# Set-up of a scan-and-FFN kernel: TensorE spreads the scales, the transfers and the low parts of the coupling come in another order

**Trace summary.** The page is one execution under the profiler, slowest core; times in us unless marked ns, Lnnn a source line. Parts: engine busy times, 40 slices in busy tenths (PEclk is TensorE's granted clock), DMA queues, the critical chain, the costliest instruction groups (busy, mean ns, idle before and its releaser), DMA issues.

```text
span 1506.8 us, 90757 instructions
## 1 busy us (share of the span) xinstructions
PE 1413.9 (94%) x36992; PEld 1395.7 (93%) x36992; DVE 1450.1 (96%) x11277; ACT 718.9 (48%) x4836; POOL 12.2 (1%) x38
## 2 busy tenths in 40 slices
PE   0277999999999999999999999999999999999998
PEld 0166999999999999999999999999999999999998
DVE  6999999999999999999999999999999999999991
ACT  2144454545454554545454555545445455544541
POOL 0000000000000000000000000000000000000000
PEclk9999999999999999999999999999999999999999
DMA  9500000000000000000000000000000000000000
GB/s 250 135 7 3 15 8 7 4 25 4 21 8 22 7 4 25 4 22 7 22 8 4 25 4 23 6 21 7 5 25 4 25 4 22 7 4 25 4 21 22
DMA packets 13524, 32.70 MB, mean 22 GB/s; under 512 B 1712, under 2 KB 6064, under 8 KB 12976
## 3 DMA queue, kind: packets, MB, share of 16 engines
q1 hardware_dynamic: 13104, 26.89, 6.8%
HBM read 22.69 MB, written 4.19 MB: 18 GB/s over the span
## 4 chain that ended last, share of the span: by engine, by line
PE 87%; DVE 8%; issue 0%; ACT 0%; POOLq 0%; DVEq 0%; POOL 0%; ACTq 0%
PE scan_ps L520 51%; PE gu_ps L297 22%; PE y_ps L309 14%; DVE th L592 1%; DVE q_stage L630 1%; DVE with_q L586 1%; DVE q_sq L596 1%; DVE scan_ps L604 1%; DVE q_stage L628 1%; DVE q_cub L599 1%; DVE p_part L586 1%; DVE with_p L586 0%; DVE q_raw L630 0%; DVE q_raw L628 0%; DVE p_state L708 0%
## 5 line engine op out<-in xcount | busy, mean ns | idle before, releaser
L520 PE MATMUL scan_ps<-th,wscan 128*128 128x32 f16 (+1 forms) x32768 | 1005.9, 175 | 86.8 <-ACT th L558 86.3
L520 PEld LDWEIGHTS scan_ps<-th,wscan 128*128 128x128 f16 x32768 | 923.7, 96 | 104.4 <-ACT th L558 94.5
L558 ACT ACTIVATE th<-q_stage 128x16 f16<-128x16 f32 x1536 | 318.9, 208 | 525.0 <-DVE q_stage L628 525.0
L297 PE MATMUL gu_ps<-hist,wffn 128*128 128x128 f32 x2816 | 503.3, 284 | 0.0
L297 PEld LDWEIGHTS gu_ps<-hist,wffn 128*128 128x128 f32 x2816 | 393.9, 192 | 0.0
L592 DVE TENSOR_TENSOR th<-t,th 128x16 f16<-128x16 f32 x2048 | 357.0, 174 | 0.6 <-ACT t L560 0.2
L309 PE MATMUL y_ps<-wffn,h 128*128 128x128 f32 x1408 | 323.6, 313 | 0.0
L560 ACT ACTIVATE t<-q_stage 128x16 f32<-128x16 f32 x1536 | 306.1, 199 | 0.0
L309 PEld LDWEIGHTS y_ps<-wffn,h 128*128 128x128 f32 x1408 | 209.5, 189 | 0.4 <-DVE h L325 0.4
L558 ACT ACTIVATE th<-q_raw 128x16 f16<-128x16 f32 x512 | 106.2, 207 | 213.0 <-DVE q_raw L628 175.2
L375 ACT ACTIVATE sum_r<-dr,constant 128x64 f32<-128x64 f32 x528 | 174.2, 333 | 7.4 <-DMA dr<-drive 7.4
(11 more groups left out here) (33 smaller groups left out, 535.5 us busy)
## 6 DMA issues: line engine op xcount, KB each, us to landing
raw<-packed SPq DMA_DIRECT2D x11, 768.0 KB, 8.6
dr<-drive SPq DMA_DIRECT2D x34, 128.0 KB, 3.2
sc<-scales SPq DMA_DIRECT2D x11, 384.0 KB, 9.0
xres<-x SPq DMA_DIRECT2D x16, 256.0 KB, 3.7
out<-osb SPq DMA_DIRECT2D x16, 256.0 KB, 2.9
coup<-coupling_t SPq DMA_DIRECT2D x1, 1024.0 KB, 14.5
q_raw<-cond_t SPq DMA_DIRECT2D x1, 16.0 KB, 1.9
bias<-bias_t SPq DMA_DIRECT2D x1, 2.0 KB, 1.7
```

Of the source, the lines that this page charges most:

```text
L297: i = nc.tensor.matmul(gu_ps[b][:, half * P:(half + 1) * P], wffn[:, u, j * P:(j + 1) * P], hist[1 - f.parity][:, kt].rearrange("p t b -> ...
L520: i = nc.tensor.matmul(to if both else to[:, 0], wscan[:, w, part, kt, cols], moving if both else moving[:, 0], start=first, stop=last, sk ...
L558: nc.scalar.activation(th[s % 2][:, c, 0, :], q[:, c, :], ACT.Tanh, scale=1.0 / S).then_inc(now.tanh_hi, 1)
```

**Old kernel.**

| what | value |
| --- | --- |
| median of 3 runs | 1509.6 us (1509.55 to 1509.95) |
| profiled execution, its own time | 1508.73 us |
| its span in the profile | 1506.8 us |
| VectorE busy | 1450.1 us, 96% |
| TensorE matmul busy | 1413.9 us, 94% |
| ScalarE busy | 718.9 us, 48% |
| HBM read and written | 22.69 MB and 4.19 MB |
| granted TensorE clock, mean | 0.999 |

**Computes.**

```python
# scan: 256 steps of a four-stage Runge-Kutta integration, batch 8, 512 neurons
def _derivative(q, p, drive, coupling, bias):
    i_couple = jnp.tanh(q) @ coupling.T
    dq = q - q ** 3 / 3.0 - p + drive + i_couple + bias
    dp = EPSILON * (q + ALPHA - BETA * p)
    return (dq, dp)
# FFN on the states of all steps; its weights come as 4-bit words and f16 scales
def _dequant_fp4(packed_i32, scales_f16, group_size):
    w = packed_i32.astype(jnp.uint32)
    shifts = jnp.arange(8, dtype=jnp.uint32) * 4
    nib = w[:, :, None] >> shifts & jnp.uint32(15)
    vals = _FP4_LUT[nib.astype(jnp.int32)].reshape(out_f, in_p * 8)
    s = scales_f16.astype(jnp.float32).T
    return vals * jnp.repeat(s, group_size, axis=1)   # group_size 128
gate_up = jnp.einsum('bsh,oh->bso', x, w_gu)          # x: the states, 8 x 256 x 512
h = jax.nn.silu(gate) * up                            # 1408 wide
y = jnp.einsum('bsi,hi->bsh', h, w_down)
return x_in + y / sqrt(mean(y * y) + EPS)             # x_in is also the drive of the scan
```

**Change tried.** The scales of all units come in one transfer onto one partition (`sc`, 1 x 16896 f16), ahead of all others. For each unit TensorE multiplies a row of ones with that unit's scales, in three f16 matmuls of 512 columns with one contracted row, into three banks of PSUM that the scan uses later; a unit's matmuls wait until VectorE has finished the unit before. VectorE's third operation reads the scales from PSUM in f32 in place of SBUF in f16. There are four word buffers in place of three. The order of the transfers is: scales, words of unit 0, initial state and bias, words of units 1 to 3, drive, words of unit 4, coupling, the other words. VectorE unpacks all 11 units one after the other and makes the low parts of the coupling last.

```diff
-UNPACK_BUFS = 3
+UNPACK_BUFS = 4
...
-        sc = [sb(f"sc{i}", [P, UW], F16) for i in range(UNPACK_BUFS)]
+        sc = sb("sc", [1, UNITS, UW], F16)
+        ones = sb("ones", [1, P], F16)
...
                     sp.dma_start(raw[b][:, :], words.to_broadcast([P // 8, 8, UW])).then_inc(raw_in[b], 16)
-                    sp.dma_start(sc[b][:, :], scales[u:u + 1, :].to_broadcast([P, UW])).then_inc(raw_in[b], 16)
-
+
+                sp.dma_start(sc[0:1, :, :], scales.unsqueeze(0)).then_inc(scales_in, 16)
+                load_unit(0)
                 sp.dma_start(q_raw[:, :, :], cond_t).then_inc(scan_in, 16)
                 sp.dma_start(bias[:, :], bias_t).then_inc(scan_in, 16)
-                load_unit(0)
+                for u in range(1, UNPACK_BUFS):
+                    load_unit(u)
                 for half in range(2):
                     sp.dma_start(dr[:, half * HS:(half + 1) * HS], drive[half]).then_inc(loaded, 16)
-                load_unit(1)
-                load_unit(2)
+                load_unit(UNPACK_BUFS)
                 sp.dma_start(coup[:, :, :], coupling_t).then_inc(coup_in, 16)
-                for u in range(3, UNITS):
+                for u in range(UNPACK_BUFS + 1, UNITS):
                     load_unit(u)
                 sp.wait_ge(loaded, 32)
 
+            @block.tensor
+            def _(pe):
+
+                pe.wait_ge(ones_set, 1)
+                pe.wait_ge(scales_in, 16)
+                for u in range(UNITS):
+                    if u:
+                        pe.wait_ge(dq_w32, u)
+                    for n in range(UW // 512):
+                        cols = slice(n * 512, (n + 1) * 512)
+                        nc.tensor.matmul(scan_ps[:, cols], ones[0:1, :], sc[0:1, u, cols],
+                                         start=True, stop=True).then_inc(scales_wide, 1)
+
             @block.gpsimd
             def _(pool):
+                nc.gpsimd.memset(ones[0:1, :], 1.0).then_inc(ones_set, 1)
...
-                    dve.wait_ge(raw_in[b], 32 * (u // UNPACK_BUFS + 1))
+                    dve.wait_ge(raw_in[b], 16 * (u // UNPACK_BUFS + 1))
...
-                    nc.vector.scalar_tensor_tensor(wffn[:, u, :], fp4, FP4_BITS, sc[b][:, :],
+                    dve.wait_ge(scales_wide, UW // 512 * (u + 1))
+                    nc.vector.scalar_tensor_tensor(wffn[:, u, :], fp4, FP4_BITS, scan_ps[:, 0:UW],
                                                    ALU.mult, ALU.mult).then_inc(dq_w32, 1)
 
-                for u in range(UNPACK_BUFS + 1):
+                for u in range(UNITS):
                     unpack(u)
...
                     nc.vector.scalar_tensor_tensor(wscan[:, n, 1], coup[:, :, :], coef * S, wscan[:, n, 0],
                                                    ALU.mult, ALU.subtract)
-                for u in range(UNPACK_BUFS + 1, UNITS):
-                    unpack(u)
```

More of the change, by code:

```diff
@@ L273, in program @@
         iota_done = sem("iota_done")
+        scales_in = sem("scales_in")
+        ones_set = sem("ones_set")
+        scales_wide = sem("scales_wide")
         setup_link = sem("setup_link")
```

**Predicted.** The set-up was taken as bound partly by transfers, partly by VectorE; 7.6, 41.1, 0.3, 6.69 and about 0.5 us put the scan start near 56.2 us, 8.0 earlier: 1509.6 - 8.0 = 1501.6 us, range 1499.5 to 1504.8.

**Effect.** The kernel needs nearly the same time, 0.38% less.

| kernel | median us | runs | ratio to before, 95% interval |
| --- | --- | --- | --- |
| before | 1509.64 | 1509.11 to 1510.07 | |
| after | 1503.88 | 1502.88 to 1504.45 | 0.9962 (0.9952 to 0.9972) |

The kernel became faster by 5.8 us, 0.38%. In the profiled executions the span went from 1506.8 to 1501.7 us; the start of the scan moved from 64.23 to 59.93 us, 4.30 us earlier, and the scan and its tail took 1441.8 us in place of 1442.6.

What follows compares the result with a forecast made beforehand.

Steps and rivals of the forecast that it cites:

- VectorE's third operation: In each set-up unit, VectorE's operation that takes in the scales should keep its 1.76 us when reading PSUM.
- the mechanism: In the set-up, 4.3 MB of wide scales leave the queue, nearly all waits go, and the scan starts 8.0 us earlier.
- the first unpack: At unit 0 on VectorE, start at about 7.6 us instead of 8.55, no longer waiting for 384 KB of scales.
- The hidden work: TensorE's spreading fits beside the next unit's first two VectorE operations, 1.98 us, if it takes less.
- strongest danger: Spreading at the f32 matmuls' pace takes 3.4 us a unit, 15 us over 11 units, about 1517 us; slower given 0.03.
- The step that was off: Set-up transfers at some 261 GB/s: 768 KB a unit takes 3.0 us, under VectorE's 3.74 us, so nearly all waits go.
- all waits and the hand-over: In the set-up before the scan, short waits and the hand-over together cost about 0.5 us.
- The other terms: Set-up on VectorE: 11 x 3.74 = 41.1 us of units, 0.3 us for the first scan row, 6.69 us of low parts.

**Why the prediction was right, and where its sum was off.**

The forecast was 1501.6 us with a range of 1499.5 to 1504.8; the kernel took 1503.88 us. The direction and the mechanism were right, the gain too large: 8.0 us forecast, 5.8 measured (4.2 to 7.2 by the interval), of which the trace shows 4.30 as an earlier scan start, 59.93 us for 64.23. That the time fell inside the range is partly luck: 4.30 us alone would have given 1505.3, above the range, and the rest lies outside the set-up, where the forecast saw no gain.

**The main cause.** Before, VectorE waited again and again for transfers, and the spreading takes the wide scales out of the queue: 9.84 MB in 42 us in place of 14.29 MB in 57 us. With the spreading undone alone and all else of the change kept, the kernel took 1512.52 us, 0.23% slower than before (0.13 to 0.34%); so the rest of the change, taken together, gives no gain by itself. The spreading by itself took the kernel to 1506.23 us, 0.24% faster (0.15 to 0.34%), where the whole change has 0.38% (0.28 to 0.48%); the intervals overlap, so how much of the gain it makes by itself is not resolved. Beside the spreading the order of the transfers adds to it: with spreading and four buffers, the low parts in the middle in both (one unit apart), the kernel took 1506.36 us in the old order and 1501.20 us in the new one (ratios 0.9971 to 0.9991 and 0.9937 to 0.9966), and the scan began at 62.52 and at 58.18 us.

In the set-up of the changed kernel the waits ahead of units 1 to 10 fell from 7.0 to 2.15 us and the units themselves from 41.5 to 41.0 us in all, while the first unpack came 1.11 us later; that makes the 4.30 us.

**The hidden work was hidden.** The prediction took TensorE's spreading to fit beside VectorE's next two operations (1.98 us) and named as its strongest danger a pace that would need 3.4 us a unit. Three matmuls took 1.46 us, as the timeline of unit 1 shows:

```profile
13.52 1.46 PE L433 MATMUL scan_ps<-sc,ones 1*128 1x512 f16 x3 [7.45 <-DVE wffn L488]
```

VectorE's third operation took 1754 ns from PSUM against 1759 from SBUF, as assumed. The Trainium skill, VectorE: DVE Perf Modes, section "Why PSUM operands drop a tier", says that a PSUM operand caps an f32 operation at the 1x mode, one result a cycle; the trace shows no loss from it, the operation being no quicker from SBUF.

**The step that was off: when the words arrive.** The prediction divided all bytes by the queue's busy time and took 261 GB/s, so 3.0 us for 768 KB of words, and let nearly all waits go. That mean held scales and coupling as well. In stretches without the coupling the busy queue moved 230 GB/s, in a stretch with it 306, as the windows of the kernel after show (length, then busy us and count of the engines, granted clock, DMA share, GB/s):

```profile
12.00:16.00 4.00, 1.46 (x3) 0.27 (x3) 3.93 (x4) 0.00 (x0) 0.00 (x0) 1.00 1.04 232
20.00:24.00 4.00, 1.45 (x3) 0.27 (x3) 3.93 (x4) 3.92 (x16) 0.00 (x0) 1.00 1.01 306
28.00:32.00 4.00, 1.46 (x3) 0.27 (x3) 1.82 (x3) 4.00 (x3) 0.00 (x0) 1.00 1.01 230
```

At 230 GB/s a unit's words need 3.4 us, hardly less than the 3.71 us in which VectorE uses them, so there is little slack to catch up the drive and the coupling that stand between the words. Two terms of the sum were mis-sized:

- the first unpack came at 9.66 us, not 7.6. The prediction's own parts, 8.55 less 1.5 for the scales and 0.9 more for small operations, give 7.95. The words of unit 0 landed at 8.1 us (issue 1.14 plus 7.0), later than before (7.4: issue 1.63 plus 5.8), though the scales behind them were gone; the bias landed behind them at 8.67, and then came 0.99 us of small operations, which the kernel before had made while it waited. The rate accounts for 0.4 us of this at most (3.4 for 3.0);
- one wait of 2.15 us came ahead of unit 5, whose words stand behind the coupling, where 0.5 us was allowed for all waits and the hand-over. With the coupling transferred last this wait was gone and the scan began at 58.34 us.

The other terms held: 40.96 us for 11 units (41.1 forecast), 0.20 for the first row (0.3), 6.69 us of low parts, 0.27 us of hand-over. Measured, the sum is 9.66 + 40.96 + 2.15 + 0.20 + 6.69 + 0.27 = 59.93 us, where the forecast had 56.2.

**One part of sixteen comes late.** A transfer of words reports its landing in sixteen parts, and the traces hold the time of each. In the kernel before, and with the spreading undone, the last part of every unit's words came at most 0.09 us after the fifteenth. In all six kernels with the spreading it came late while the queue was busy: by 0.43 to 1.14 us in the kernel after, by 1.42 to 1.87 with the coupling last. For unit 5 of the kernel after fifteen parts were there at 29.61 us and the last at 30.45, so 0.84 of the 2.15 us of waiting are this lag. With the spreading alone it was 3.41 us at unit 3, more than the whole wait there (3.27). What the kernels with the lag have in common is the transfer of all scales onto one partition: in the kernel after a single packet of 33.8 KB that took 2.00 us from 1.65 us on, while the words' packets begin at 2.58 us, so that it ends 1.07 us after they begin. That this packet causes the lag fits, but is not shown: no run spreads that transfer over several partitions. Nor is it shown how much of what the new order gains is a smaller lag.

**The low parts last are a loss here, not a gain.** Before, they filled time in which VectorE had nothing to unpack: unit 3 was done at 29.2 us, and the scales of unit 4 landed at 34.5. With them put back in the middle of the changed kernel they fill the wait for unit 5, and the scan began at 58.18 us, 1.75 us earlier (1501.20 us, ratio 0.9952, 0.9937 to 0.9966, which overlaps the change's interval).

**What the set-up does not explain.** The medians moved 5.8 us and the scan start 4.3. In the profiled executions of before, after and the six variants made from them, scan and tail took 1441.7 to 1442.6 us; before and after differ by 0.8 us of that, and the profiled execution of the kernel before was 0.9 us quicker than its median, that of the kernel after 0.35 us. Nothing in the change was seen to touch the scan. Still open is why the kernel with the spreading alone has runs in two groups 3 us apart (the lag of the last part is of that size in its slow execution, and no fast one was profiled), and why putting state and bias ahead of all words, which a separate kernel tried in one execution, delayed unit 5 by 1.74 us (scan start 61.67 us).

**What to carry to other kernels.**

Take the rate for a forecast from a stretch that moves the kind of transfer that stays, not from the mean of a queue whose mix is about to change: 230 against 261 GB/s left 0.3 us of slack a unit in place of 0.7. Look at when the last part of a transfer lands, not only at the queue's mean rate. In this busy queue a fourth buffer beside the spreading let the words of unit 3 be issued 9 us sooner (5.7 for 14.7 us), and they landed 0.9 us sooner only; it bought nothing that could be told from noise (ratio 0.9981 against 0.9976 without it), where a new order bought 4.3 us of set-up. Work that does not need the transfer an engine waits for belongs into that wait: taken to the end, the low parts stood on the path with their full 6.69 us.

**What the runs showed of the hardware.**

The broadcast of words, 16 rows each read for eight partitions, ran at 230 GB/s with the queue's share at 1.0 (28 to 32 us), while the 2 us window of the kernel after from 22 to 24 us, in which the coupling comes, shows 380 GB/s at 0.99:

```profile
22.00:24.00 2.00, 0.41 (x1) 0.00 (x0) 1.97 (x2) 1.99 (x9) 0.00 (x0) 1.00 0.99 380
```

The Trainium skill, DMA: Bandwidth & Descriptors, section "Specifications", names about 358 GB/s as the share of HBM of one core and 435 GB/s as the ceiling of the fabric. Over these 2 us the coupling's stretch, at 380, lies above the first and below the second; the words stay far below both, and no run here shows why.

The spreading's matmuls of 512 columns with one contracted row ran at the lower level of TensorE's clock. The three of unit 1 began at 13.52, 13.92 and 14.35 us, the last two 0.43 us apart; the timeline of a stretch that begins later shows these two. The 33 matmuls took 619 ns each on average, with ends that the profile models.

```profile
13.92 1.06 PE L433 MATMUL scan_ps<-sc,ones 1*128 1x512 f16 x2
```

At a column a cycle, 512 columns would be an estimated 0.43 us at 1.2 GHz and 0.21 us at 2.4 GHz. The engine had been idle for 7.45 us. The windows show a granted clock of 1.00 for this stretch, but the trace's first clock record stands 151.6 us into the span, so that 1.00 is no measurement. The FFN's f32 matmuls of 128 columns, which begin at 149.1 us, show the two levels: the first four took 421 ns in the median, sixteen from 152.6 us on took 275. The Trainium skill, TensorE: Matmul & The Clock Gate, section "Single matmul latency", gives (219 + 512) / 1.2 = 609 ns for the lower level and (398 + 512) / 2.4 = 379 ns for the upper; the 619 ns agree with the lower.
